# Attention scores by blocks of 8 tokens in four 32-column parts of the TensorE array, in a recommender tower on one core

## The chip, the cores and the metric

One Trainium2 chip, one of its cores. The metric is the time of one execution of the whole kernel on the device, in microseconds (us). The engines are named as the profile names them: PE is TensorE's matmuls, PEld its weight loads, DVE is VectorE, ACT is ScalarE, POOL is GpSimd.

## The reference

1024 samples go through two encoders (2048 to 2048 to 4 slots of 512, with layer norm and GELU), an attention over the 4 slots of each sample, an interaction stage and a small tower. The change is in the attention:

```python
ar = jnp.einsum('bhnd,bhmd->bhnm', qr, kr) + jnp.einsum('bhnd,bhmd->bhnm', qi, ki)
ai = jnp.einsum('bhnd,bhmd->bhnm', qi, kr) - jnp.einsum('bhnd,bhmd->bhnm', qr, ki)
mag = jnp.sqrt(ar ** 2 + ai ** 2 + 1e-08) * HD ** (-0.5)
w = jax.nn.softmax(mag, axis=-1)
out_r = jnp.einsum('bhnm,bhmd->bhnd', w, vr)
out_i = jnp.einsum('bhnm,bhmd->bhnd', w, vi)
```

Here b is the sample (1024), h one of 8 heads, n and m are slots (4), d is 64. So each sample needs only a 4 x 4 table of scores per head, twice (real and imaginary).

## The kernel before

The stage `attention` runs over 8 chunks of 128 samples. A chunk has T = 512 tokens (4 slots x 128 samples), held in G = 4 groups of 128 tokens; a group has the 4 slots of GB = 32 samples. Each chunk is done in two halves of 4 heads (`hh` 0 and 1). The order on each engine is written out by hand in a function `body`, and semaphores tie the engines together.

`qk_tile` and `v_tile` make the projections q, k and v on PE: each is 4 x 3 matmuls of 128 x 128 weights with 512 moving columns (three products of high and low halves). ACT (`take_even`) and DVE (`take_odd`, `take_v`) move them from the banks `proj` to SBUF. `ks` and `q2` hold k and q with real and imaginary parts stacked, group by group, so that the 128 tokens of a group lie side by side.

`scores` on PE, L938 to L949: for head h and group g, the group's 128 tokens of `ks` are the weights and its 2 x 128 columns of `q2` the moving operand. Two heads fill one bank `scp`. The result holds products of every sample of the group with every other; `take_scores` on DVE multiplies it by `mask` (the own sample of the 32) and sums 32 columns wide, which leaves 16 numbers per partition in `sc`. There are 8 such calls per half. `v_tile` takes its weights from `s_hi` and `s_lo` with a step of G = 4 tokens (`g:T:G`, L919 to L935), `qk_tile` from `wt_hi` and `wt_lo` side by side; in the trace the former carry the names `proj<-wt_hi,s_hi` (256 of each of three lines), the latter `proj<-s_hi,wt_hi` (512 of each). The scores' matmul is float32, and the trace shows two MATMUL records and two LDWEIGHTS for each one that the program issues.

Then `magnitudes` (DVE), a square root (ACT), `turn_magnitudes` (PE), `less_maximum` (DVE), the exponent (ACT), `normalize` (DVE), `turn_probabilities` (PE), `keep_turned` (DVE) and `expand` (POOL) make the softmax and spread it into the block matrices `pt`. `attend` on PE multiplies `v` with `pt`, one group a call, in two banks `avp`; ACT (`take_o`) and DVE (`take_o_low`) empty them.

On PE the first half's scores stand between the 8 v tiles of the chunk. The second half's scores stand after its q and k tiles, mixed with the 4 attends of the first half. The second half's 4 attends come after the next chunk's first q and k tiles, and then the v tiles start again. The line numbers below are those of the profile.

Of the kernel before, what the change touches and what calls it, by code (L numbers as in the profile page):

```python
# [27 lines left out]
ALU = mybir.AluOpType  # L28
ACT = mybir.ActivationFunctionType
AX_X = mybir.AxisListType.X  # L30

P = 128
B, IN, HID, D, N, H, OUT = 1024, 2048, 2048, 512, 4, 8, 512
# [7 lines left out]
CREDIT = 2  # L41
# [420 lines left out]

G = 4
GB = P // G
T = N * P
HH = H // 2

# [21 lines left out]
def attention(nc, sems, head, qkv_w, qk_bias, v_bias, ids, tables, st, s_dram, wo_w, int_w, o_dram):  # L489
    with ExitStack() as ctx:  # L490
        def sb(name, shape, dt=F32):
            return ctx.enter_context(nc.sbuf_tensor(name, shape, dt))
# [4 lines left out]
        def ps(name, shape):  # L497
            return ctx.enter_context(nc.psum_tensor(name, shape, F32))


        wt_hi = sb("wt_hi", [P, 6, DT, D], F32R)
        wt_lo = sb("wt_lo", [P, 6, DT, D], F32R)
        s_hi = sb("s_hi", [P, 2, DT, T], F32R)
        s_lo = sb("s_lo", [P, 2, DT, T], F32R)

        q2 = sb("q2", [P, HH, 2, T])
        ks = sb("ks", [P, HH, T])
        v = sb("v", [P, G, H, 2, HD])
        pt = sb("pt", [P, G * HH, P])
        o_out = sb("o_out", [P, 2, HH, T])  # L510
        o_low = sb("o_low", [P, 2, HH, T])
        masked = sb("masked", [P, 2, 16, GB])
        vb = sb("vb", [P, 2, D])
        ids_sb = sb("ids_sb", [P, CH, N], mybir.dt.int32)
        qkb = sb("qkb", [P, 4, DT])
        neg_b = sb("neg_b", [P, DT])
        ident = sb("ident", [P, P])
        mask = sb("mask", [P, GB])
        sc = sb("sc", [P, G, 2, 2, 2, N])
        sc_sq = sb("sc_sq", [P, G * HH, 2, N])  # L520
        mag2 = sb("mag2", [P, G * HH, N])
        mag = sb("mag", [P, G * HH * N])
        top = sb("top", [G * HH * N, GB])
        ex = sb("ex", [G * HH * N, N, GB])
        den = sb("den", [G * HH * N, GB])
        w_t = sb("w_t", [P, G * HH * N])
        tiny = sb("tiny", [P, 1])
        proj = [ps(f"proj{u}", [P, T]) for u in range(2)]
        scp = [ps(f"scp{u}", [P, T]) for u in range(2)]
        avp = [ps(f"avp{u}", [P, T]) for u in range(2)]  # L530
        tp = ps("tp", [P, T])
        R = G * HH * N

        halves = [x for t in (v[:, :, :, :, :].rearrange("p g h r d -> p (g h r d)"),
                              o_out[:, :, :, :].rearrange("p u h t -> p (u h t)")) for x in (t[:, 0:DT * D], t[:, DT * D:])]
# [16 lines left out]
        score_masked = sem("score_masked")  # L552
        score_out = sem("score_out")
# [4 lines left out]
        top_set = sem("top_set")  # L558
        less_top = sem("less_top")
# [12 lines left out]
        set_up = sem("set_up")  # L572

        block = ctx.enter_context(nc.Block())
# [63 lines left out]
        def _(pool):  # L638
# [12 lines left out]
            def expand(c, hh):  # L651

                pool.wait_ge(av_done, 8 * c + 4 * hh + CREDIT)
                pool.wait_ge(w_t_set, 2 * c + hh + 1)
                pool.tensor_tensor(pt[:, :, :].rearrange("p a (n b) -> p (a n) b", b=GB),  # L655
                                   w_t[:, :].unsqueeze(2).broadcast_to([P, R, GB]),
                                   mask[:, :].unsqueeze(1).broadcast_to([P, R, GB]), ALU.mult).then_inc(pt_set, 1)

# [103 lines left out]
        def _(dve):  # L762
# [1 line left out]
            dve.sem_inc(o_low_set, CREDIT)  # L764
            dve.sem_inc(score_out, CREDIT)
            dve.wait_ge(set_up, 2)
            dve.tensor_reduce(mask[:, :], ident[:, :].rearrange("p (m b) -> p b m", m=N), AX_X, ALU.add).then_inc(set_up, 1)

            def low_w(m):
                dve.wait_ge(w_hi_done, m + 1)  # L770
# [38 lines left out]

            def take_scores(c, hh, i):  # L810

                n = 16 * c + 8 * hh + i
                dve.wait_ge(score_done, n + 1)
                dve.tensor_tensor(masked[:, i % 2], scp[i % 2][:, :].rearrange("p (a b) -> p a b", b=GB),
                                  mask[:, :].unsqueeze(1).broadcast_to([P, 16, GB]), ALU.mult).then_inc(score_masked, 1)
                dve.wait_ge(score_masked, n + 1)
                dve.tensor_reduce(sc[:, i // 2, i % 2].rearrange("p h x n -> p (h x n)"), masked[:, i % 2],  # L817
                                  AX_X, ALU.add).then_inc(score_out, 1)

            def take_o_low(c, hh, g):  # L820
                dve.wait_ge(o_set, 8 * c + 4 * hh + g + 1 + CREDIT)
                dve.tensor_tensor(o_low[:, hh, :, g:T:G].bitcast(F32R), avp[g % 2][:, :].rearrange("p (h t) -> p h t", h=HH),
                                  o_out[:, hh, :, g:T:G], ALU.subtract).then_inc(o_low_set, 1)

            def magnitudes(n):
                dve.wait_ge(score_out, 8 * n + 8 + CREDIT)
                s = sc[:, :, :, :, :, :].rearrange("p g a h x n -> p (g a h) x n")
                dve.tensor_tensor(sc_sq[:, :, :, :], s, s, ALU.mult).then_inc(squared2, 1)
                dve.wait_ge(squared2, n + 1)
                dve.tensor_tensor(mag2[:, :, :], sc_sq[:, :, 0, :], sc_sq[:, :, 1, :], ALU.add).then_inc(mag2_set, 1)  # L830

            def less_maximum(n):
                dve.wait_ge(mag_turned, n + 1)
                turned = tp[0:R, 0:P]
                dve.tensor_reduce(top[:, :], turned.rearrange("p (m b) -> p b m", m=N), AX_X, ALU.max).then_inc(top_set, 1)
                dve.wait_ge(top_set, n + 1)
                dve.tensor_tensor(ex[:, :, :], turned.rearrange("p (m b) -> p m b", m=N),
                                  top[:, :].unsqueeze(1).broadcast_to([R, N, GB]), ALU.subtract).then_inc(less_top, 1)

            def normalize(n):  # L840
                dve.wait_ge(exp_set, n + 1)
# [3 lines left out]
                dve.wait_ge(den_inv, n + 1)  # L845
                dve.tensor_tensor(ex[:, :, :], ex[:, :, :], den[:, :].unsqueeze(1).broadcast_to([R, N, GB]),
                                  ALU.mult).then_inc(prob_set, 1)

            def keep_turned(n):
                dve.wait_ge(prob_turned, n + 1)  # L850
                dve.wait_ge(pt_set, n + CREDIT)
                dve.tensor_copy(w_t[:, :], tp[:, P:P + R]).then_inc(w_t_set, 1)  # L852

# [11 lines left out]
            def body(c, last):  # L865
                for i in range(8):
                    take_v(c, i)
                    take_scores(c, 0, i)
                magnitudes(2 * c)
                qk(c, 1, 2 * c)  # L870
                for i in range(8):
                    take_scores(c, 1, i)
                    if i % 2 == 0:
                        take_o_low(c, 0, i // 2)
                magnitudes(2 * c + 1)
                if not last:
                    qk(c + 1, 0, 2 * c + 1)
                else:
                    less_maximum(2 * c + 1)
                    normalize(2 * c + 1)  # L880
                    keep_turned(2 * c + 1)
                    low_wo(0)
                    low_wo(1)
                for g in range(G):
                    take_o_low(c, 1, g)
# [10 lines left out]
        def _(pe):  # L896
# [38 lines left out]
                last.then_inc(proj_done, 1)  # L935

            def scores(c, hh, i):
                g = i // 2  # L938
                n = 16 * c + 8 * hh + i
                if i == 0:  # L940

                    pe.wait_ge(odd_out, PER * c + qk_at[hh] + 8 + CREDIT)
                    pe.wait_ge(even_out, 16 * c + 8 * hh + 8 + CREDIT)

                pe.wait_ge(score_out, n - 1 + CREDIT)
                for a in range(2):
                    h = 2 * (i % 2) + a
                    last = pe.matmul(scp[i % 2][:, a * 2 * P:(a + 1) * 2 * P], ks[:, h, g * P:(g + 1) * P],  # L948
                                     q2[:, h, :, g * P:(g + 1) * P], start=a == 0, stop=a == 1, skip_group_check=True)  # L949
                last.then_inc(score_done, 1)  # L950

            def turn_magnitudes(n):
# [9 lines left out]
            def attend(c, hh, g):  # L962
                if g == 0:
                    pe.wait_ge(pt_set, 2 * c + hh + 1 + CREDIT)
                    pe.wait_ge(odd_out, PER * c + V0 + 8 + CREDIT)
                n = 8 * c + 4 * hh + g
                pe.wait_ge(o_low_set, n - 1 + CREDIT)
                for a in range(HH):
                    last = pe.matmul(avp[g % 2][:, a * P:(a + 1) * P],
                                     v[:, g, HH * hh + a].rearrange("p r d -> p (r d)"),  # L970
                                     pt[:, g * HH + a, :], start=a == 0, stop=a == HH - 1, skip_group_check=True)
                last.then_inc(av_done, 1)

            def qk(c, hh, n=None):
# [10 lines left out]
            def body(c, last):  # L985
                for i in range(8):
                    v_tile(c, i)
                    scores(c, 0, i)
                qk(c, 1, 2 * c)
                for i in range(8):  # L990
                    if i % 2 == 0:
                        attend(c, 0, i // 2)
                    scores(c, 1, i)
                if not last:
                    qk(c + 1, 0, 2 * c + 1)
                else:
                    turn_magnitudes(2 * c + 1)
                    turn_probabilities(2 * c + 1)
                for g in range(G):
                    attend(c, 1, g)  # L1000
# [874 lines left out]
```

## Time and profile before

| what | us |
|---|---|
| median of 3 runs | 3185.67 |
| range of the runs | 3185.35 to 3188.17 |
| the profiled execution | 3186.32 |
| its span, first to last instruction | 3184.2 |
| PE busy | 2963.8 (93%) |
| DVE busy | 1583.5 (50%) |

A group of rows names the instructions of one source line and shape, with the number of them, their busy time and the mean length of one. A matmul's length takes in its way through the array, so matmuls overlap: the distance between two starts, not the length, is what a matmul costs in a row of them. The attention's body runs from 1588 us to 2340 us of the span.

### The profile page before, as it was taken

What the parts mean: (1) busy time and instruction counts of PE and PEld (TensorE: products, weight loads), DVE (VectorE), ACT (ScalarE), POOL (GpSimd) and SP (SyncE); (2) the same over time, 40 slices, a digit from 0 to 9 for tenths busy, and PEclk for the clock granted to TensorE, in tenths of its full rate; (3) what the DMA queues carried; (4) which work ended last, traced back from release to release, by engine and by line L of the source; (5) the groups of instructions that cost most, each with busy time, mean ns of one, the idle gap of its engine ahead of it and who ended that gap; (6) DMA issues with size and microseconds to landing.
All of it is one profiled execution on the core that took longest, in us unless ns stands there. A gap on an engine that the chain in (4) does not pass through costs nothing. (4 is left out here: it accounts for less than half of the span.)

```text
span 3184.2 us, 39116 instructions
## 1 busy us (share of the span) xinstructions
PE 2963.8 (93%) x13344; PEld 2424.1 (76%) x13344; DVE 1583.5 (50%) x1812; ACT 1036.5 (33%) x1319; POOL 819.5 (26%) x346
## 2 busy tenths in 40 slices
PE   8999999999999999999799999999969999937998
PEld 7888788787888778788588888788848778724666
DVE  2135534312115535511266566666567777668870
ACT  3122423312212333421322333323344544411433
POOL 4444444344444444444330000000010110000000
PEclk9999999999999999999899999999989999968999
DMA  4232344544322234444422223232265454374310
GB/s 153 92 99 92 99 128 144 178 144 133 99 97 94 92 106 139 142 135 145 179 81 86 73 79 105 89 96 88 49 200 195 162 210 169 129 280 179 153 72 1
DMA packets 237764, 396.90 MB, mean 125 GB/s; under 512 B 16626, under 2 KB 153842, under 8 KB 227955
## 3 DMA queue, kind: packets, MB, share of 16 engines
q1 hardware_dynamic: 236658, 395.74, 37.7%
q8 instruction: 52, 0.85, 0.1%
q0 software_dynamic: 1024, 0.07, 0.1%
q14 instruction: 30, 0.24, 0.0%
HBM read 284.59 MB, written 111.15 MB: 124 GB/s over the span
## 5 line engine op out<-in xcount | busy, mean ns | idle before, releaser
L206 POOL TENSOR_TENSOR w_lo<-raw,w_hi 128x1024 fp32r<-128x1024 f32 x272 | 675.6, 2484 | 851.1 <-ACT w_hi L222 851.1
L416 PE MATMUL acc<-act_hi,w_hi 128*128 128x512 f32 x1664 | 652.9, 392 | 31.0 <-DVE act_lo L378 14.2
L418 PE MATMUL acc<-act_hi,w_lo 128*128 128x512 f32 x1664 | 649.6, 390 | 0.0
L417 PE MATMUL acc<-act_lo,w_hi 128*128 128x512 f32 x1664 | 649.5, 390 | 0.0
L222 ACT ACTIVATE w_hi<-raw 128x1024 fp32r<-128x1024 f32 x272 | 288.0, 1059 | 949.2 <-PE acc L418 936.4
L416 PEld LDWEIGHTS acc<-act_hi,w_hi 128*128 128x128 f32 x1664 | 313.8, 189 | 102.0 <-issue 17.1
L417 PEld LDWEIGHTS acc<-act_lo,w_hi 128*128 128x128 f32 x1664 | 313.8, 189 | 65.9 <-issue 1.0
L418 PEld LDWEIGHTS acc<-act_hi,w_lo 128*128 128x128 f32 x1664 | 313.6, 188 | 65.5
L326 DVE TENSOR_SCALAR stage<-acc,bias 128x512 fp32r<-128x512 f32 x64 | 47.8, 746 | 366.5 <-PE acc L418 366.0
L900 PE MATMUL proj<-s_hi,wt_hi 128*128 128x512 f32 x512 | 207.8, 406 | 20.1 <-DMA s_lo<-s_scratch 15.8
L655 POOL TENSOR_TENSOR pt<-w_t,mask 128x2048 f32<-128x2048 f32 x16 | 60.3, 3771 | 645.5 <-DVE w_t L852 645.5
L416 PE MATMUL acc<-hid_hi,w_hi 128*128 128x512 f32 x512 | 201.3, 393 | 6.0 <-POOL w_lo L206 6.0
L902 PE MATMUL proj<-s_hi,wt_lo 128*128 128x512 f32 x512 | 200.9, 392 | 0.0
L901 PE MATMUL proj<-s_lo,wt_hi 128*128 128x512 f32 x512 | 200.9, 392 | 0.0
L418 PE MATMUL acc<-hid_hi,w_lo 128*128 128x512 f32 x512 | 199.3, 389 | 0.0
L417 PE MATMUL acc<-hid_lo,w_hi 128*128 128x512 f32 x512 | 199.2, 389 | 0.0
L313 DVE TENSOR_SCALAR y_r<-acc,bias 128x512 f32 x32 | 24.0, 751 | 285.4 <-PE acc L418 285.4
L948 PE MATMUL scp<-q,ks 128*128 128x256 f32 x512 | 133.3, 385 | 22.6 <-DVE sc L817 21.3
L1297 PE MATMUL kps<-m_hi,a_hi 128*128 128x512 f32 x384 | 149.4, 389 | 0.0
L1298 PE MATMUL kps<-m_lo,a_hi 128*128 128x512 f32 x384 | 149.4, 389 | 0.0
L1299 PE MATMUL kps<-m_hi,a_lo 128*128 128x512 f32 x384 | 149.4, 389 | 0.0
L900 PEld LDWEIGHTS proj<-s_hi,wt_hi 128*128 128x128 f32 x512 | 97.0, 189 | 44.3 <-issue 18.8
(195 smaller groups left out, 4874.0 us busy)
## 6 DMA issues: line engine op xcount, KB each, us to landing
raw<-in_enc_w SPq DMA_DIRECT2D x272, 512.0 KB, 3.5
s_scratch<-stage SPq DMA_DIRECT2D x128, 256.0 KB, 4.4
s_hi<-s_scratch SPq DMA_DIRECT2D x16, 1024.0 KB, 4.8
s_lo<-s_scratch SPq DMA_DIRECT2D x16, 1024.0 KB, 6.8
o_scratch<-o_out SPq DMA_DIRECT2D x128, 128.0 KB, 2.4
o_scratch<-o_low SPq DMA_DIRECT2D x128, 128.0 KB, 2.4
head_o_hi<-o_scratch SPq DMA_DIRECT2D x16, 1024.0 KB, 8.3
head_o_lo<-o_scratch SPq DMA_DIRECT2D x16, 1024.0 KB, 10.3
```

Source lines behind the costliest of these rows:

```text
L206: pool.tensor_tensor(dst, raw[:, u, :], hi.bitcast(F32), ALU.subtract).then_inc(lo_done, 1)
L222: act.activation(dst, raw[:, u, :], ACT.Copy).then_inc(hi_done, 1)
L416: pe.matmul(acc[u][:, :], wh, hi[:, kk, :], start=kk == 0, stop=False)
L417: pe.matmul(acc[u][:, :], wh, lo[:, kk, :], start=False, stop=False)
L418: last = pe.matmul(acc[u][:, :], wl, hi[:, kk, :], start=False, stop=kk == KT - 1)
L900: pe.matmul(out, a_hi, b_hi, start=first, stop=False)
L901: pe.matmul(out, a_hi, b_lo, start=False, stop=False)
L902: return pe.matmul(out, a_lo, b_hi, start=False, stop=last)
L948: last = pe.matmul(scp[i % 2][:, a * 2 * P:(a + 1) * 2 * P], ks[:, h, g * P:(g + 1) * P], q2[:, h, :, g * P:(g + 1) * P], start=a == 0, st ...
L1297: pe.matmul(out, a_h, b_h, start=first, stop=False)
L1298: pe.matmul(out, a_h, b_l, start=False, stop=False)
L1299: return pe.matmul(out, a_l, b_h, start=False, stop=last)
```

## The change

A group is cut into J = 4 blocks of BB = 8 samples, that is 32 tokens, block j having every fourth token of the group from the j-th on. For each head, group and block the 32 tokens of `ks` are the weights of a matmul with 2 x 32 moving columns of `q2`, and its result goes to partitions 32j to 32j+31 of the bank, in the part of the array at column 32j. One call of `scores` now does two heads and all four groups and blocks, 32 matmuls, and fills a bank with 512 columns (64 sets of 8). There are 2 calls per half where there were 8. `take_scores` masks and sums 8 columns wide with a new mask `own`, and is also called twice per half. `less_maximum` reads its columns in the new order and writes `ex` in the old one. The second half's two calls now stand ahead of the first half's four attends on PE, and on DVE `magnitudes` stands ahead of the four `take_o_low`.

```diff
@@ -462,6 +462,8 @@
 G = 4
 GB = P // G
+BB = 8
+J = GB // BB
 T = N * P
 HH = H // 2
...
@@ -509,18 +513,19 @@
-        masked = sb("masked", [P, 2, 16, GB])
+        masked = sb("masked", [P, 2, SCORES, BB])
-        sc = sb("sc", [P, G, 2, 2, 2, N])
+        own = sb("own", [P, BB])
+        sc = sb("sc", [P, HH, G, 2, N])
-        top = sb("top", [G * HH * N, GB])
+        top = sb("top", [G * HH * N, J, BB])
@@ -764,7 +768,8 @@
-            dve.tensor_reduce(mask[:, :], ident[:, :].rearrange("p (m b) -> p b m", m=N), AX_X, ALU.add).then_inc(set_up, 1)
+            dve.tensor_reduce(mask[:, :], ident[:, :].rearrange("p (m b) -> p b m", m=N), AX_X, ALU.add)
+            dve.tensor_reduce(own[:, :], ident[:, :].rearrange("p (z b) -> p b z", b=BB), AX_X, ALU.add).then_inc(set_up, 1)
@@ -809,12 +814,12 @@
             def take_scores(c, hh, i):
-                n = 16 * c + 8 * hh + i
+                n = 4 * c + 2 * hh + i
                 dve.wait_ge(score_done, n + 1)
-                dve.tensor_tensor(masked[:, i % 2], scp[i % 2][:, :].rearrange("p (a b) -> p a b", b=GB),
-                                  mask[:, :].unsqueeze(1).broadcast_to([P, 16, GB]), ALU.mult).then_inc(score_masked, 1)
+                dve.tensor_tensor(masked[:, i], scp[i][:, :].rearrange("p (a b) -> p a b", b=BB),
+                                  own[:, :].unsqueeze(1).broadcast_to([P, SCORES, BB]), ALU.mult).then_inc(score_masked, 1)
                 dve.wait_ge(score_masked, n + 1)
-                dve.tensor_reduce(sc[:, i // 2, i % 2].rearrange("p h x n -> p (h x n)"), masked[:, i % 2],
+                dve.tensor_reduce(sc[:, 2 * i:2 * i + 2].rearrange("p h g x n -> p (h g x n)"), masked[:, i],
                                   AX_X, ALU.add).then_inc(score_out, 1)
             def take_o_low(c, hh, g):
@@ -832,10 +837,12 @@
             def less_maximum(n):
                 dve.wait_ge(mag_turned, n + 1)
                 turned = tp[0:R, 0:P]
-                dve.tensor_reduce(top[:, :], turned.rearrange("p (m b) -> p b m", m=N), AX_X, ALU.max).then_inc(top_set, 1)
+                dve.tensor_reduce(top[:, :, :], turned.rearrange("p (j m b) -> p j b m", m=N, b=BB), AX_X, ALU.max).then_inc(top_set, 1)
                 dve.wait_ge(top_set, n + 1)
-                dve.tensor_tensor(ex[:, :, :], turned.rearrange("p (m b) -> p m b", m=N),
-                                  top[:, :].unsqueeze(1).broadcast_to([R, N, GB]), ALU.subtract).then_inc(less_top, 1)
+                dve.tensor_tensor(ex[:, :, :].rearrange("p m (b j) -> p m b j", j=J),
+                                  turned.rearrange("p (j m b) -> p m b j", m=N, b=BB),
+                                  top[:, :, :].rearrange("p j b -> p b j").unsqueeze(1).broadcast_to([R, N, BB, J]),
+                                  ALU.subtract).then_inc(less_top, 1)
             def normalize(n):
                 dve.wait_ge(exp_set, n + 1)
@@ -865,14 +872,15 @@
             def body(c, last):
                 for i in range(8):
                     take_v(c, i)
-                    take_scores(c, 0, i)
+                    if i < 2:
+                        take_scores(c, 0, i)
                 magnitudes(2 * c)
                 qk(c, 1, 2 * c)
-                for i in range(8):
+                for i in range(2):
                     take_scores(c, 1, i)
-                    if i % 2 == 0:
-                        take_o_low(c, 0, i // 2)
                 magnitudes(2 * c + 1)
+                for g in range(G):
+                    take_o_low(c, 0, g)
                 if not last:
                     qk(c + 1, 0, 2 * c + 1)
                 else:
@@ -935,18 +943,20 @@
                 last.then_inc(proj_done, 1)
             def scores(c, hh, i):
-                g = i // 2
-                n = 16 * c + 8 * hh + i
+                n = 4 * c + 2 * hh + i
                 if i == 0:
-
                     pe.wait_ge(odd_out, PER * c + qk_at[hh] + 8 + CREDIT)
                     pe.wait_ge(even_out, 16 * c + 8 * hh + 8 + CREDIT)
                 pe.wait_ge(score_out, n - 1 + CREDIT)
                 for a in range(2):
-                    h = 2 * (i % 2) + a
-                    last = pe.matmul(scp[i % 2][:, a * 2 * P:(a + 1) * 2 * P], ks[:, h, g * P:(g + 1) * P],
-                                     q2[:, h, :, g * P:(g + 1) * P], start=a == 0, stop=a == 1, skip_group_check=True)
+                    h = 2 * i + a
+                    for g in range(G):
+                        for j in range(J):
+                            block = slice(g * P + j, (g + 1) * P, J)
+                            last = pe.matmul(scp[i][j * GB:(j + 1) * GB, (a * G + g) * 2 * GB:(a * G + g + 1) * 2 * GB],
+                                             ks[:, h, block], q2[:, h, :, block], start=a == 0 and g == 0,
+                                             stop=a == 1 and g == G - 1, skip_group_check=True, tile_position=(0, j * GB))
                 last.then_inc(score_done, 1)
             def turn_magnitudes(n):
@@ -968,7 +978,7 @@
                 for a in range(HH):
                     last = pe.matmul(avp[g % 2][:, a * P:(a + 1) * P],
                                      v[:, g, HH * hh + a].rearrange("p r d -> p (r d)"),
-                                     pt[:, g * HH + a, :], start=a == 0, stop=a == HH - 1, skip_group_check=True)
+                                     pt[:, a * G + g, :], start=a == 0, stop=a == HH - 1, skip_group_check=True)
                 last.then_inc(av_done, 1)
             def qk(c, hh, n=None):
@@ -985,12 +995,13 @@
             def body(c, last):
                 for i in range(8):
                     v_tile(c, i)
-                    scores(c, 0, i)
+                    if i < 2:
+                        scores(c, 0, i)
                 qk(c, 1, 2 * c)
-                for i in range(8):
-                    if i % 2 == 0:
-                        attend(c, 0, i // 2)
+                for i in range(2):
                     scores(c, 1, i)
+                for g in range(G):
+                    attend(c, 0, g)
                 if not last:
                     qk(c + 1, 0, 2 * c + 1)
                 else:
```

PE, the loop's body after the q and k tiles of the second half (scp are the scores' banks, avp those of attend). Before:

```order
L964 REGISTER_ALU
L967 ISA [waits odd_out,pt_set]
L969 MATMUL avp<-pt,v 128x128 [waits o_low_set]
L969 MATMUL avp<-pt,v 128x128 x3
L942 REGISTER_ALU
L943 REGISTER_ALU [waits odd_out]
L948 MATMUL scp<-q,ks 128x256 [waits score_out,even_out]
L948 MATMUL scp<-q,ks 128x256
L948 MATMUL scp<-q,ks 128x256 [waits score_out]
L948 MATMUL scp<-q,ks 128x256
L967 REGISTER_ALU
L969 MATMUL avp<-pt,v 128x128 [waits o_low_set]
```

Now:

```order
L948 REGISTER_ALU
L949 REGISTER_ALU [waits odd_out]
L951 REGISTER_ALU [waits even_out]
L957 MATMUL scp<-q,ks 32x64 [waits score_out]
L957 MATMUL scp<-q,ks 32x64 x31
L951 REGISTER_ALU
L957 MATMUL scp<-q,ks 32x64 [waits score_out]
L957 MATMUL scp<-q,ks 32x64 x31
L974 REGISTER_ALU
L977 ISA [waits odd_out,pt_set]
L979 MATMUL avp<-pt,v 128x128 [waits o_low_set]
L979 MATMUL avp<-pt,v 128x128 x3
L977 REGISTER_ALU
```

Eight calls of two times two matmuls of 128 x 256 have become two of 32 matmuls of 32 x 64; they no longer alternate with the attends, which follow one another.

DVE at the same place (masked and sc belong to the scores, o_low to the attends). Before:

```order
L813 REGISTER_ALU
L814 TENSOR_TENSOR masked<-scp,mask 128x512
L817 TENSOR_REDUCE sc<-masked 128x16
L821 ISA
L822 TENSOR_TENSOR o_low<-avp,o_out 128x512
L813 REGISTER_ALU
L814 TENSOR_TENSOR masked<-scp,mask 128x512
L817 TENSOR_REDUCE sc<-masked 128x16
L813 REGISTER_ALU
```

Now:

```order
L818 REGISTER_ALU
L819 TENSOR_TENSOR masked<-scp,own 128x512
L822 TENSOR_REDUCE sc<-masked 128x64
L818 REGISTER_ALU
L819 TENSOR_TENSOR masked<-scp,own 128x512
L822 TENSOR_REDUCE sc<-masked 128x64
L831 ISA
L833 TENSOR_TENSOR sc_sq<-sc 128x128
L835 TENSOR_TENSOR mag<-sc_sq 128x64
L826 ISA
L827 TENSOR_TENSOR o_low<-avp,o_out 128x512
L826 REGISTER_ALU
L827 TENSOR_TENSOR o_low<-avp,o_out 128x512
L826 REGISTER_ALU
L827 TENSOR_TENSOR o_low<-avp,o_out 128x512
```

The pair for the scores came 8 times with an o_low after every other one; now it comes twice, then the two operations of the magnitudes, then the o_low.

## Rows read from the trace of the kernel before

**Rows 1.** The page: busy time by engine, and granted clock by slice
```profile
PE 2963.8 (93%) x13344; PEld 2424.1 (76%) x13344; DVE 1583.5 (50%) x1812; ACT 1036.5 (33%) x1319; POOL 819.5 (26%) x346
...
PEclk9999999999999999999899999999989999968999
```

**Rows 2.** Windows: length, busy PE, PEld, DVE, ACT, POOL, then clock, DMA
```profile
1588.52:1638.29 49.77, 49.66 (x217) 43.99 (x215) 27.18 (x43) 9.46 (x14) 30.07 (x30) 1.00 0.16 44
1638.29:1652.60 14.31, 11.34 (x65) 9.33 (x64) 12.33 (x18) 6.31 (x6) 0.00 (x0) 1.00 0.38 148
...
1675.79:1681.01 5.22, 3.85 (x34) 3.64 (x32) 2.80 (x3) 3.37 (x4) 0.00 (x0) 1.00 0.00 0
1588.52:2340.00 751.48, 704.59 (x3269) 606.93 (x3267) 459.65 (x693) 243.14 (x309) 86.76 (x45) 0.99 0.32 92
```

**Rows 3.** Groups by line and shape: the work that the change touches
```profile
L948 PE MATMUL scp<-q,ks 128*128 128x256 f32 x512 | 133.3, 385 | 22.6 <-DVE sc L817 21.3 <-issue 0.5
...
L814 DVE TENSOR_TENSOR masked<-scp,mask 128x512 f32<-128x512 f32 x128 | 88.1, 688 | 22.1 <-PE scp L948 22.1
L817 DVE TENSOR_REDUCE sc<-masked 128x16 f32<-128x512 f32 x128 | 87.8, 686 | 4.4
...
L822 DVE TENSOR_TENSOR o_low<-avp,o_out 128x512 fp32r<-128x512 f32 x64 | 67.8, 1079 | 21.2 <-ACT o_out L734 21.2
```

**Rows 4.** Timeline (start, length, instruction): a v tile's end, scores, a v tile's start
```profile
1683.57 0.40 PE L901 MATMUL proj<-wt_lo,s_hi 128*128 128x512 f32 x1
1683.57 0.31 PEld L902 LDWEIGHTS proj<-wt_hi,s_lo 128*128 128x128 f32 x1
1683.80 0.39 PE L902 MATMUL proj<-wt_hi,s_lo 128*128 128x512 f32 x1
...
1684.03 1.02 PE L948 MATMUL scp<-q,ks 128*128 128x256 f32 x4
...
1684.70 0.60 PE L900 MATMUL proj<-wt_hi,s_hi 128*128 128x512 f32 x1
...
1685.14 0.40 PE L901 MATMUL proj<-wt_lo,s_hi 128*128 128x512 f32 x1
```

**Rows 5.** Timeline of PE: the second half's scores among four attends
```profile
1638.29 1.05 PE L969 MATMUL avp<-pt,v 128*128 128x128 f32 x8
...
1645.52 1.05 PE L969 MATMUL avp<-pt,v 128*128 128x128 f32 x8
...
1648.19 1.13 PE L948 MATMUL scp<-q,ks 128*128 128x256 f32 x4 [0.74 <-DVE sc L817]
1649.15 1.05 PE L969 MATMUL avp<-pt,v 128*128 128x128 f32 x8
...
1652.60 0.58 PE L900 MATMUL proj<-s_hi,wt_hi 128*128 128x512 f32 x1
```

**Rows 6.** Timeline of PE: four attends with no scores among them
```profile
1675.79 1.95 PE L969 MATMUL avp<-pt,v 128*128 128x128 f32 x16
1679.11 2.15 PE L969 MATMUL avp<-pt,v 128*128 128x128 f32 x16 [1.37 <-DVE o_low L822]
1681.01 0.60 PE L900 MATMUL proj<-wt_hi,s_hi 128*128 128x512 f32 x1
```

**Rows 7.** Groups by line and shape: weight loads (PEld)
```profile
L900 PEld LDWEIGHTS proj<-s_hi,wt_hi 128*128 128x128 f32 x512 | 97.0, 189 | 44.3 <-issue 18.8 <-DVE wt_lo L771 4.7
...
L900 PEld LDWEIGHTS proj<-wt_hi,s_hi 128*128 128x128 f32 x256 | 79.2, 309 | 4.8 <-issue 3.2
...
L954 PEld LDWEIGHTS tp<-ident,mag 128*64 128x64 f32 x32 | 3.2, 139 | 9.1 <-issue 5.3 <-ACT mag L746 3.8
```

**Rows 8.** Timeline of PE around a matmul with 64 columns of weights
```profile
1658.03 0.39 PE L902 MATMUL proj<-s_hi,wt_lo 128*128 128x512 f32 x1
1658.35 0.43 PE L954 MATMUL tp<-ident,mag 128*64 128x128 f32 x2
1658.71 0.50 PE L900 MATMUL proj<-s_hi,wt_hi 128*128 128x512 f32 x1
```

More of the change, by code:

```diff
@@ L498, in ps @@
             return ctx.enter_context(nc.psum_tensor(name, shape, F32))
+        R = G * HH * N
+        SCORES = 512 // BB
         wt_hi = sb("wt_hi", [P, 6, DT, D], F32R)
@@ L531, in attention @@
         tp = ps("tp", [P, T])
-        R = G * HH * N
         halves = [x for t in (v[:, :, :, :, :].rearrange("p g h r d -> p (g h r d)"),
@@ L825, in magnitudes @@
             def magnitudes(n):
-                dve.wait_ge(score_out, 8 * n + 8 + CREDIT)
-                s = sc[:, :, :, :, :, :].rearrange("p g a h x n -> p (g a h) x n")
+                dve.wait_ge(score_out, 2 * n + 2 + CREDIT)
+                s = sc[:, :, :, :, :].rearrange("p h g x n -> p (h g) x n")
                 dve.tensor_tensor(sc_sq[:, :, :, :], s, s, ALU.mult).then_inc(squared2, 1)
```

## The prediction

> **What bounds the kernel now.** I read the page first: PE is busy 93% of the span, DVE 50%, and the granted clock is near full in nearly all slices [rows 1]. So a change on DVE counts only where PE waits for DVE, and a change on PE counts in full. The attention's body takes 751 us for 8 chunks at a granted clock of 0.99, about 94 us each [rows 2]. The change touches two places in a chunk.
>
> In the first place, among the v tiles, PE is bound: 49.66 of 49.77 us are busy [rows 2]. There a call of scores is four MATMUL records, starting (1.02 - 0.385) / 3 = 0.21 us apart [rows 3, 4]. From the call's start to the next v tile's first matmul it is 0.67 us, and that matmul's successor comes 0.44 us later where the tile's others come 0.23 us apart [rows 4]: a call costs 0.67 + 0.20 = 0.87 us, and 8 calls 7.0 us.
>
> In the second place, 14.31 us from the first attend to the next q and k tile, PE is busy 11.3 us and DVE 12.3 us [rows 2]. The repeating piece is 3.63 us from one attend to the next [rows 5]. DVE has two mask-and-sum pairs and one o_low in it, 2 x (0.688 + 0.686) + 1.079 = 3.8 us by the means [rows 3]; PE waits 0.74 us in it for DVE [rows 5]. Here DVE sets the pace. What four attends cost without any scores stands in the trace too, after the next chunk's first q and k tiles: 5.22 us, with one wait for o_low in it [rows 2, 6].
>
> **The change, part by part.** DVE: 6 of 8 mask-and-sum pairs go in each of 16 halves, 96 x 1.374 = 132 us of DVE [rows 3]. The remaining ones still read 512 columns and I take them at the same price. Among the v tiles this is off the path. In the second place it removes the pace of 3.63 us, and the attends follow one another: 5.22 us. DVE then has two pairs and the magnitudes before its first o_low, under 3.5 us; PE needs at least two calls of scores, an attend, and then ACT's emptying of the bank comes first, so this is covered. If a call of scores fell below 1 us the cover would be gone and about 1 us a chunk would come back.
>
> PE: let S be what a new call costs. A chunk before paid 7.0 + 14.31; now it pays 2S + 2S + 5.22. So a chunk changes by 4S - 16.1 us, and **break-even is S = 4.0 us**. Everything hangs on S.
>
> A new call issues 32 matmuls of 32 weight columns and 64 moving columns. Each should be two records, as now (512 records for 256 issued) [rows 3], so 64 pairs of a load and a matmul, against 4 pairs. By columns alone: 256 take 0.21 us, so 64 take 0.053 us, and 64 pairs one after another are 3.4 us, just what the four calls they replace took on PE (4 x 0.87 = 3.5). The four parts of the array may go beyond that, the access patterns may take it away.
>
> The weights first. They are read with a step of 4 floats. The trace has this step in the v tiles' weights: a load of 128 columns takes 309 ns, against 189 ns for columns side by side, and 64 columns side by side take 139 ns [rows 7]. So a column costs (189 - 139) / 64 = 0.78 ns side by side and 0.94 ns more, 1.72 ns, with the step. 32 such columns are 0.055 us. A load starts where the matmul ahead of it starts (1683.57 and 1683.57) [rows 4], not earlier; the second record of a product can't then start before its own load is through. That makes 0.055 us a floor for the pair: 64 x 0.055 = 3.5 us.
>
> The moving columns have the same step. No row shows a moving operand with a step. From below it is free, 0.053 us; from the loads' price it is 64 x 1.72 = 0.110 us if each element is fetched once for the two passes of a record, and 0.220 us if it is fetched for each pass. I take 0.110, since the step's row is the nearest and says that a fetch with this step takes more than twice the time of one without.
>
> The Trainium skill (SBUF — State Buffer, the note on cachelines under Door 1: The DMA port swizzle) has a rule that speaks against this change: data lies in lines of 16 bytes, and accesses that each go to a new line lose speed; 4 floats are exactly one line. The trace agrees for the weights (309 against 189 ns); for moving data no row here shows it. By the rule the matmul's price is above 0.053 us; without it S would be near the floor.
>
> How far do the four parts overlap? The two records of one product use the same part, so they follow each other, 0.110 us apart. The next product is in another part; its matmul may start when its load is through, 0.055 us after the one before started. Then a product is 0.165 us and a pair 0.083. With no overlap a pair is 0.110. I take **0.09 us**, nearer the first, as the order of load and matmul in the rows allows it.
>
> Entering and leaving: two records with 64-column weights sit between two projections; 1658.71 - 1658.03 = 0.68 us, less one projection (0.23) and two matmuls of 128 columns (2 x 0.11, from 16 records in 1.95 us) leaves 0.24 us [rows 6, 8]. I charge it per call.
>
> S = 64 x 0.09 + 0.24 = 6.0 us. A chunk changes by 24.0 - 16.1 = +7.9 us, eight by **+64 us**. The profiled execution took 3186.3 us (0.6 above the median of the runs, 3185.7), so the forecast is 3250 us.
>
> Smaller parts at nothing: the extra mask is made once, a DVE operation in the preparation, while the projections' weights are still coming. The softmax chain's operations keep their sizes (64 x 128), and in all chunks but the last it runs behind the next q and k tiles; doubled prices of two of them would be 0.6 us in 23 us of cover [rows 2]. In the last chunk that cover is missing, where it would be 1 us once. POOL's and SP's work keeps its order; the o_low that SP's stores wait for end some 2S + 5 us after the stretch's start, about as before.
>
> **Rivals.** *The parts run side by side and the step costs nothing on top.* Then the loads and matmuls of neighbouring parts overlap and only the two records of a product follow each other, 0.053 us each: a pair is 0.027, S = 2.0 us, a chunk -8.1, in all -65 us: 3122 us. It decides as soon as a pair is under 0.059 us, (4.0 - 0.24) / 64. For it: a part of the array is free while its neighbour works, and the loads are a fourth as wide. Against it: the loads' step in the rows, and the floor. TensorEngine Tiling of the Trainium skill (Theoretical Speedup) gives up to 4 times for four column parts; TensorE: Matmul & The Clock Gate there (Part 3) has 2.38 times measured for three. No row here shows either. Chance 0.22.
>
> *The load is the limit.* Matmuls overlap so well that only the stepped loads count: 0.055 a pair, S = 3.76, a chunk -1.0, in all -8 us: 3178 us; with a little friction nothing changes. For it: the loads alone are in the trace. Chance 0.15, of which 0.05 a little faster, 0.08 no change, 0.02 slower.
>
> *The moving data is fetched for each pass.* A record 0.220, a product 0.275, a pair 0.138: S = 9.0, a chunk +20, in all +161 us: 3347 us. For it: 0.21 us for 256 columns is 0.83 ns a column, time enough for two fetches where 512 columns of one pass take 0.23 us [rows 4]. Chance 0.12.
>
> *The clock falls.* The granted clock is 1.00 in all of the first chunk's stretches [rows 2]. With a quarter of the array's columns at work for two calls in a row it might fall to the lower of its levels, 1.2 GHz, for the end of the scores and the attends behind them. Half of a 17 us stretch at half speed, on top of the forecast, adds some 8.6 us a chunk: 3319 us. For it: some slices near the kernel's end show less than full clock [rows 1]. Chance 0.06.
>
> **How the numbers follow.** The forecast, slower, has 0.45; its own range is 3230 (a pair of 0.08) to 3291 (0.11). A measurement of this kernel tells about 0.2%, 6 us, from no change. Slower: 0.45 + 0.12 + 0.06 + 0.02 = 0.65. Within 0.2%: 0.08. Faster: 0.22 + 0.05 = 0.27. The range goes down to the first rival and leaves the last two out, 0.18: 3120 to 3310 us.
>
> **What would show it.** In the new trace: 2048 MATMUL records of scp; their distance in a call (0.09 right, under 0.059 wrong in sign); LDWEIGHTS of 32 columns about 89 + 55 = 144 ns long (the fixed part is 189 - 128 x 0.78 = 89 ns); no wait of PE for sc; four attends at 5.2 us; DVE busy about 130 us less; the clock still 1.00. The prediction is wrong if parts overlap within a product's two records, or if stepped moving data costs nothing.

## The result and the profile after

The changed kernel takes 3141.93 us, median of 4 runs (3140.79 to 3143.3), against 3186.92 us for the kernel before, median of its 4 runs (3185.35 to 3194.37). The ratio is 0.9858, with a 95% interval of 0.9845 to 0.987: 45 us faster, where 64 us slower was forecast. The profiled execution took 3140.79 us with a span of 3139.0 us.

The page first: PE's busy time has fallen by 41 us and DVE's by 125 us, and PE still has 93% [rows 1].

```profile
PE 2922.5 (93%) x14880; PEld 2393.5 (76%) x14880; DVE 1458.2 (46%) x1621; ACT 1034.7 (33%) x1319; POOL 819.0 (26%) x346
...
PEclk9999999999999999999899999999979999968999
```

The groups by line and shape: the scores' matmuls and weight loads, and their two DVE operations [rows 3, 7]. There are 2048 matmul records, as forecast, but together they keep PE busy for 67 us where 512 records took 133. The loads are 140 ns long (144 was forecast from the step's price). DVE's two operations cost what they cost before, a quarter as often.

```profile
L957 PE MATMUL scp<-q,ks 128*32 128x64 f32 x2048 | 67.4, 302 | 8.0 <-DVE ks L807 8.0
...
L957 PEld LDWEIGHTS scp<-q,ks 128*32 128x32 f32 x2048 | 60.9, 140 | 15.6 <-issue 14.4 <-DVE ks L807 1.3
...
L819 DVE TENSOR_TENSOR masked<-scp,own 128x512 f32<-128x512 f32 x32 | 22.1, 692 | 46.5 <-PE scp L957 46.5
L822 DVE TENSOR_REDUCE sc<-masked 128x64 f32<-128x512 f32 x32 | 22.0, 687 | 1.1
```

A call among the v tiles, on PE's timeline [rows 4]. From the last projection's matmul to the next's first it is 2.42 us, less one distance of 0.23; the next tile's second matmul comes 0.23 us late (0.46 after its first instead of 0.23, as 1589.34 and 1589.80 show after the call before). So a call costs 2.4 us. The 64 records start (2.16 - 0.302) / 63 = 0.0295 us apart.

```profile
1589.34 0.63 PE L908 MATMUL proj<-wt_hi,s_hi 128*128 128x512 f32 x1
1589.80 0.40 PE L909 MATMUL proj<-wt_lo,s_hi 128*128 128x512 f32 x1
...
1592.15 0.40 PE L910 MATMUL proj<-wt_hi,s_lo 128*128 128x512 f32 x1
1592.48 2.16 PE L957 MATMUL scp<-q,ks 128*32 128x64 f32 x64
1594.57 0.62 PE L908 MATMUL proj<-wt_hi,s_hi 128*128 128x512 f32 x1
```

The second place, PE's timeline [rows 5, 6]: the last projection before it starts at 1634.46, so PE is free at about 1634.69; the next projection starts at 1645.31. That is 10.6 us against 14.3. In it two calls take 4.0 us and four attends 5.4 us, with a wait of 1.47 us for o_low, and there is a wait that was not there before: 1.02 us for the last ks.

```profile
1634.46 0.39 PE L910 MATMUL proj<-s_hi,wt_lo 128*128 128x512 f32 x1
1635.87 4.10 PE L957 MATMUL scp<-q,ks 128*32 128x64 f32 x128 [1.02 <-DVE ks L807]
1639.89 2.05 PE L979 MATMUL avp<-pt,v 128*128 128x128 f32 x16
1643.41 2.14 PE L979 MATMUL avp<-pt,v 128*128 128x128 f32 x16 [1.47 <-DVE o_low L827]
1645.31 0.48 PE L908 MATMUL proj<-s_hi,wt_hi 128*128 128x512 f32 x1
```

So a chunk gained 7.0 - 2 x 2.4 = 2.2 us in the first place and 14.3 - 10.6 = 3.7 us in the second, 5.9 us, and eight chunks 47 us; the profiled executions differ by 45.5 us.

The same call, seen in windows of about 0.12 us each. The counts in brackets are all instructions at work in a window, the ones that began earlier too: four matmuls in the first 0.13 us, then four more with each 0.12 us, and eight weight loads in the first window.

```profile
core 0: us, PE busy (x) PEld busy (x) DVE busy (x), PEclk, DMA share, GB/s
1592.47:1592.60 0.13, 0.12 (x4) 0.12 (x8) 0.00 (x0) 1.00 0.00 0
1592.60:1592.72 0.12, 0.12 (x8) 0.12 (x12) 0.00 (x0) 1.00 0.00 0
```

This is the picture that the experiments had to explain: four records begin nearly together, and the next four 0.118 us later (64 x 0.0295 / 16 rounds). 0.118 us is 64 columns at 1.84 ns.

### The profile page after: what moved, and what is told of

The parts are those of the page before. It is cut to its first block and busy times, and to the rows that moved or that the text cites. A ratio compares the mean times of both kernels' runs of the same rounds, so it can differ in the third digit from the quotient of the medians.

```text
span 3139.0 us, 41878 instructions
## 1 busy us (share of the span) xinstructions
PE 2922.5 (93%) x14880; PEld 2393.5 (76%) x14880; DVE 1458.2 (46%) x1621; ACT 1034.7 (33%) x1319; POOL 819.0 (26%) x346
## 5 line engine op out<-in xcount | busy, mean ns | idle before, releaser
L416 PE MATMUL acc<-act_hi,w_hi 128*128 128x512 f32 x1664 | 652.8, 392 | 28.8 <-DVE act_lo L378 14.4
L1308 PE MATMUL wops<-head_o_hi,head_wo_hi 128*128 128x512 f32 x256 | 103.2, 403 | 26.1 <-ACT a_raw L1176 13.5
```

Source lines behind the costliest of these rows:

```text
L416: pe.matmul(acc[u][:, :], wh, hi[:, kk, :], start=kk == 0, stop=False)
L1308: pe.matmul(out, a_h, b_h, start=first, stop=False)
```

## The experiments

After the result I held this theory: records are handed out in program order, but each of the four parts of the array works off a short line of its own. A record keeps its part busy for as long as its 64 stepped moving columns take, 0.118 us. The rivals: the weight loads set the round; a pair costs 0.03 us whatever it does; matmuls start strictly in program order. Ten kernels were run. Each was timed beside the kernel before, whose medians were 3186.5 to 3187.3 us, and the ratios are to it; a difference from the changed kernel (3141.93 us) compares medians of different sessions.

**Is it the parts?** The loops over block and group were swapped, so that four products in a row go to one part.

```diff
-                    for g in range(G):
-                        for j in range(J):
+                    for j in range(J):
+                        for g in range(G):
```

> The changed kernel with block j in the outer loop and group g in the inner one, so that four products in a row go to the same 32 columns of the array. Same result. Parts theory (four records run side by side because neighbouring products lie in different parts; a round of four lasts 0.118 us, the time of one record's 64 stepped moving columns): records in one part must follow each other, 64 x 0.118 = 7.6 us a call against 2.2 now, 32 calls, about +170 us: 3310 us. Issue theory (a pair costs 0.030 us whatever it does): no change, 3142 us.

3217.49 us, ratio to the kernel before 1.0095 (1.0078 to 1.0111): 76 us slower than the changed kernel. PE's timeline of a call:

```profile
1587.04 4.58 PE L957 MATMUL scp<-q,ks 128*32 128x64 f32 x64
1591.56 0.63 PE L908 MATMUL proj<-wt_hi,s_hi 128*128 128x512 f32 x1
```

The issue rival is out: the same 64 records with the same shapes now start (4.58 - 0.298) / 63 = 0.068 us apart. But the full 7.6 us is not reached either. From the first start to the last it is 4.58 - 0.30 = 4.28 us, about 36 rounds of 0.118: eight records of one part, of which the last four overlap with the first four of the next part, 8 x 4 + 4. This gave the line a length, four records, which I then used to forecast two more orders.

**Is the line four records long?** First, products alternate between two parts.

```diff
-                    for g in range(G):
-                        for j in range(J):
+                    for g, j in [(g, 2 * jp + x) for jp in range(J // 2) for g in range(G) for x in range(2)]:
```

> The changed kernel with the products ordered so that eight in a row alternate between two of the four parts. Same result. Theory (records are handed out in program order, but each part works off its own short line of about four records, so parts run independently): blocks of 16 records over two parts need 8 rounds each and overlap by 4, in all 4 + 4 x 4 = 20 rounds of 0.118 us = 2.4 us a call against 1.9, 32 calls, +16 us: 3158 us. Rival (matmuls start strictly in program order, so that the second record of a product holds up the next part): 32 rounds or more, 3.8 us a call, +60 us: 3203 us.

3155.7 us, ratio 0.9905 (0.9888 to 0.9921), where the line of four gave 3158 and strict order 3203. Then the block outermost, over both heads:

```diff
-                for a in range(2):
-                    h = 2 * i + a
-                    for g in range(G):
-                        for j in range(J):
+                for j in range(J):
+                    for a in range(2):
+                        h = 2 * i + a
+                        for g in range(G):
```

> The changed kernel with block j outermost, over both heads of a call: 16 records in a row go to one part. Same result. Theory of a line of about four records per part: 16 + 3 x 12 = 52 rounds of 0.118 us, 6.1 us a call against 1.9, +137 us: 3279 us. Rival that a record simply waits for the one ahead in its part and parts don't overlap in this order: 64 rounds, 7.6 us, 3325 us. Rival that the overlap comes from elsewhere: as same_part, 4.2 us a call, 3217 us.

3272.41 us in one run, where 3279 was expected. The two kernels' calls on PE's timeline, two_parts first:

```profile
1588.85 2.69 PE L957 MATMUL scp<-q,ks 128*32 128x64 f32 x64
```

```profile
1589.41 6.36 PE L957 MATMUL scp<-q,ks 128*32 128x64 f32 x64
1595.70 0.63 PE L908 MATMUL proj<-wt_hi,s_hi 128*128 128x512 f32 x1
```

The distances of records are (2.69 - 0.30) / 63 = 0.038 and (6.36 - 0.30) / 63 = 0.096 us. By the line of four they should be 20 and 52 rounds of 0.118 over 64 records, 0.037 and 0.096. Strict program order in starts was to give 0.059 and more for the first, and is out. Four orders of the same records fit one rule:

| order | rounds by the rule | 0.118 x rounds / 64, us | measured distance, us |
|---|---|---|---|
| parts in turn (the change) | 16 | 0.0295 | 0.0295 |
| two parts in turn | 20 | 0.037 | 0.038 |
| 8 records to a part | 36 | 0.066 | 0.068 |
| 16 records to a part | 52 | 0.096 | 0.096 |

The first and third lines served to find the rule, the second and fourth test it. A line shared by all parts is a rival that only the second tells apart: with five pending records in all, the same count gives 17, 29, 36 and 52 rounds, and 29 rounds would be 0.053 us a record where two_parts has 0.038. How the hardware keeps the line isn't seen in a trace.

The 0.118 us was so far only four times the distance in the changed kernel. part_deep shows it by itself, since there a call begins with records of one part alone. The scores' matmuls at work in its first four windows of 0.12 us (a record is 0.30 us long):

```profile
core 0: us, PE busy (x), PEclk, DMA share, GB/s
1589.41:1589.53 0.12, 0.12 (x1) 1.00 0.00 0
1589.53:1589.65 0.12, 0.12 (x2) 1.00 0.00 0
1589.65:1589.77 0.12, 0.12 (x3) 1.00 0.00 0
1589.77:1589.89 0.12, 0.12 (x3) 1.00 0.00 0
```

One record starts per 0.12 us with one part at work, and four with four parts.

**What sets the 0.118 us?** `q2` and `ks` were stored block by block when they leave PSUM, so that a block's 32 tokens lie side by side: both, only `q2` (moving), only `ks` (weights). The edit for both (`take_odd` alike):

```diff
-                src = proj[i % 2][0:HD, :].rearrange("p (t g) -> p g t", g=G)
+                src = proj[i % 2][0:HD, :].rearrange("p (t j g) -> p g j t", g=G, j=J)
...
-                    return x.rearrange("p (g t) -> p g t", g=G)
+                    return x.rearrange("p (g j t) -> p g j t", g=G, j=J)
...
-                                             ks[:, h, block], q2[:, h, :, block],
+                                             ks[:, h, near], q2[:, h, :, near],
```

with `near = slice(g * P + j * GB, g * P + (j + 1) * GB)`.

> The changed kernel, but q2 and ks are stored block by block when they leave PSUM, so that the 32 tokens of a block lie side by side for both operands. Same result. If stepped reads set the round of four records (parts theory with the step's price), the round falls from 0.118 to about 0.055 us, a call from 2.2 to 1.2 us: 32 x 1.0 = 32 us less, 3110 us. If the pair's 0.030 us is an issue limit, nothing changes: 3142 us. If the writes with the new order cost ACT or DVE more, it shows in their means (0.683 and 0.756 us).

> As near_both, but only q2 (the moving operand) is stored by blocks; ks keeps the step of 4. Theory that the moving columns set the round: as near_both, 3110 us. Rival that the weight loads set it (32 columns at 1.72 ns, 0.055 us each, two after each other a round): unchanged, 3142 us.

> As near_both, but only ks (the weights) is stored by blocks; q2 keeps the step of 4. Theory that the moving columns set the round: unchanged at 0.118 us, 3142 us, though the loads get 0.03 us shorter. Rival that the weight loads set it: 3110 us.

Measured: both 3109.11 us (ratio 0.9754, 0.9738 to 0.977), moving alone 3114.29 us (0.9765, 0.9749 to 0.9782), weights alone 3139.0 us (0.9847, 0.9831 to 0.9864). The groups of the three, in this order:

```profile
L958 PE MATMUL scp<-q,ks 128*32 128x64 f32 x2048 | 33.6, 220 | 8.0 <-DVE ks L807 8.0
...
L958 PEld LDWEIGHTS scp<-q,ks 128*32 128x32 f32 x2048 | 29.8, 110 | 15.5 <-issue 14.2 <-DVE ks L807 1.3
```

```profile
L960 PE MATMUL scp<-q,ks 128*32 128x64 f32 x2048 | 37.5, 228 | 8.0 <-DVE ks L809 8.0
L960 PEld LDWEIGHTS scp<-q,ks 128*32 128x32 f32 x2048 | 34.2, 147 | 15.5 <-issue 14.2 <-DVE ks L809 1.3
```

```profile
L960 PE MATMUL scp<-q,ks 128*32 128x64 f32 x2048 | 64.7, 296 | 8.0 <-DVE ks L809 8.0
L960 PEld LDWEIGHTS scp<-q,ks 128*32 128x32 f32 x2048 | 57.8, 127 | 15.5 <-issue 14.3 <-DVE ks L809 1.3
```

The moving operand carries nearly all of it: its layout alone cuts the matmuls' busy time from 67.4 to 37.5 us, that of the weights alone to 64.7. A call with both is 1.10 us long, one with the moving operand alone 1.24 and one with the weights alone 2.05, against 2.16 in the changed kernel (below in this order, the first with the projection behind it):

```profile
1594.19 1.10 PE L958 MATMUL scp<-q,ks 128*32 128x64 f32 x64
1595.22 0.63 PE L908 MATMUL proj<-wt_hi,s_hi 128*128 128x512 f32 x1
...
1592.80 1.24 PE L960 MATMUL scp<-q,ks 128*32 128x64 f32 x64
...
1594.71 2.05 PE L960 MATMUL scp<-q,ks 128*32 128x64 f32 x64
```

(1.10 - 0.219) / 63 = 0.0140 us, a round of 0.056 us, where a quarter of a 256-column record would be 0.053. So with the step a moving column costs 1.84 ns instead of 0.87; the weights' step is in the first figure too, but a call is only 0.11 us shorter without it. The writes in the new order cost what the old ones did: DVE's `ks` 756 ns and ACT's 682, against 756 and 683. That accesses which each go to a new line of 16 bytes are slower is what the Trainium skill says (SBUF — State Buffer, the note on cachelines under Door 1: The DMA port swizzle), and by these runs it holds for TensorE's moving operand, 0.118 us a round against 0.056. The forecast of the price was right; what four parts make of it was not.

**What is the new wait worth?** PE waits for ks ahead of the scores and for o_low among the attends. The scores were put between the second and the third attend (on DVE alike, with two `take_o_low` ahead of the two `take_scores`).

```diff
+                for g in range(2):
+                    attend(c, 0, g)
                 for i in range(2):
                     scores(c, 1, i)
-                for g in range(G):
+                for g in range(2, G):
                     attend(c, 0, g)
```

> The changed kernel with the second half's two scores calls between the first half's second and third attend (on DVE the first two o_low ahead of the scores' mask and sum). Same result. In the changed kernel PE waits about 1.0 us a chunk for the last ks to be written before the scores, and 1.4 us for o_low among the attends. Theory that the two waits cover each other in this order: about 10.5 us from the last projection to the next fall to 4 x 0.89 + 2 x 2.05 = 7.7 us, 8 chunks, 22 us less: 3120 us. Rival: DVE's later mask and sum holds up the third and fourth attend, and nothing is gained: 3142 us.

3122.12 us, ratio 0.9798 (0.9781 to 0.9814): 20 us less than the changed kernel, 22 were expected. In the second chunk's stretch nothing is left to wait for:

```profile
1725.44 1.95 PE L981 MATMUL avp<-pt,v 128*128 128x128 f32 x16
1727.31 4.15 PE L959 MATMUL scp<-q,ks 128*32 128x64 f32 x128
1731.39 2.05 PE L981 MATMUL avp<-pt,v 128*128 128x128 f32 x16
```

The same order in the kernel before, as a test of whether the order alone would have done it:

> The kernel before, with 128 x 256 score matmuls, in the order of attends_first: two attends, the eight scores calls, two attends. Same result. Theory (there the stretch is paced by DVE's eight mask-and-sum pairs and needs the narrow sums to gain): two o_low and eight pairs come first, 4.4 + 6 x 1.37 + 0.9 + 1.8 = 15.3 us against 14.2, 8 chunks, +9 us: 3195 us. Rival (the order alone brings what attends_first brought over the changed kernel, 20 us): 3167 us.

3198.52 us, ratio 1.0037 (1.0024 to 1.0049): slower by 12 us, where 9 were expected. Of these, 0.8 us a chunk are the longer stretch (15.2 us against 14.4), and in three chunks the granted clock fell after a wait of 2.0 us or a little more (2.06 us, and then 0.63 over the 4.6 us from 1839.00), which cost about 1 us each. The calls there come every 1.32 us, with PE waiting for DVE's sum:

```profile
1646.90 1.13 PE L950 MATMUL scp<-q,ks 128*128 128x256 f32 x4 [0.19 <-DVE sc L817]
1648.22 1.13 PE L950 MATMUL scp<-q,ks 128*128 128x256 f32 x4 [0.19 <-DVE sc L817]
```

So the order alone doesn't pay in the kernel before; with a quarter of the DVE work it does.

**Both improvements together:**

> near_both and attends_first together. Same result. The scores' two calls take 1.9 us, so the piece is 4 x 0.89 + 1.9 = 5.5 us, if the third attend (earliest 3.4 us after the first by ACT 1.1 and DVE 1.1) is not held up, against 9.3 in near_both: 8 x 3.8 = 30 us less, 3080 us. Rival: DVE has 2 o_low, two mask-and-sum pairs and two more o_low, 7.6 us in 5.5, and the next projections wait: 3095 us.

3094.91 us, ratio 0.9712 (0.9696 to 0.9728), the fastest kernel here, but 14 us under near_both instead of 30. The rival's number, 3095, came true without its cause: between the first and the last chunk nothing waits for DVE, and the piece is 5.6 us as expected (5.5). The second chunk:

```profile
1723.02 1.99 PE L960 MATMUL scp<-q,ks 128*32 128x64 f32 x128
1724.95 2.05 PE L982 MATMUL avp<-pt,v 128*128 128x128 f32 x16
1726.75 0.48 PE L910 MATMUL proj<-s_hi,wt_hi 128*128 128x512 f32 x1
```

Part of the miss was my arithmetic: near_both's piece is 8.6 us, not 9.3, so 24 us were left to gain. The rest lies in the first chunk and the last, where PE stalls without a wait that the profile names. The first chunk, and a window over what follows (0.50 is the granted clock):

```profile
1635.26 1.99 PE L960 MATMUL scp<-q,ks 128*32 128x64 f32 x128
1637.19 0.38 PE L982 MATMUL avp<-pt,v 128*128 128x128 f32 x1
1641.05 2.24 PE L982 MATMUL avp<-pt,v 128*128 128x128 f32 x15 [3.49 <-issue]
1642.95 0.77 PE L910 MATMUL proj<-s_hi,wt_hi 128*128 128x512 f32 x1
...
1642.95:1645.65 2.70, 2.70 (x8) 2.12 (x8) 2.15 (x2) 2.57 (x3) 0.00 (x0) 0.50 0.02 6
```

The stalls sum to 5.9 us over the two chunks, and the clock is at half behind the first of them. Measured from one chunk's second place to the next, near_both and near_first take 85.3 and 82.35 us in each of the five chunks that follow the first, 3.0 us gained. The first takes 86.0 and 87.8 us, 1.8 lost. From the seventh chunk's second place to the first matmul of the next stage it is 127.6 and 126.5 us, 1.1 gained where two chunks should give 6. So the two ends cost 4.8 and 4.9 us, and 24 - 9.7 is the 14 us by which the medians differ (the profiled executions differ by 12).

The stall is 0.5 and 1.2 us in the first chunk of near_both and attends_first: the faster PE runs through its records, the longer it is. The profile has a DMA queue that it calls instruction, and one 16 KB packet of it is in flight in the stall:

```profile
q8 instruction: 1, 0.02, 1.6%
```

It ends at 1639.60, and PE goes on 1.45 us later. In near_both, near_moving and attends_first the packet ends 1.40, 1.46 and 1.41 us before PE goes on, in the last chunks of near_first and attends_first 1.44 and 1.28 us, and from 1700 to 2160 us, in the chunks between, near_first has no such packet. That fits PE waiting for its instructions where code runs for the first time; no experiment moved the packet to test it.

**How much cover does DVE have?** Each mask multiplication was done three times into the same buffer, with waits between.

> The changed kernel with each mask multiplication on DVE done three times into the same buffer. Same result; it adds 32 x 2 x 0.69 = 44 us to DVE. Theory (among the v tiles DVE is covered; in the second place the first o_low can start about 6.3 us after the scores begin, and DVE reaches it after 6.0 us now, 8.2 us with the extra work): 1.9 us a chunk, +15 us: 3157 us. Rival 1, DVE is off the path altogether: 3142 us. Rival 2, every DVE microsecond counts: 3186 us.

3172.41 us, ratio 0.9953 (0.9936 to 0.997): 30 us slower than the changed kernel, twice the expected 15. The wait for o_low grew as expected, from 1.47 to 3.35 us, 1.9 us a chunk. Most of the other half is the clock. Windows over the two calls, the wait, the last two attends and the tiles behind them:

```profile
core 0: us, PE busy (x) PEld busy (x) DVE busy (x) ACT busy (x) POOL busy (x), PEclk, DMA share, GB/s
1638.19:1644.35 6.16, 6.16 (x144) 5.77 (x144) 3.75 (x6) 0.77 (x1) 0.00 (x0) 1.00 0.91 338
1644.35:1647.70 3.35, 0.00 (x1) 0.00 (x0) 3.21 (x7) 1.23 (x2) 0.00 (x0) 0.96 0.02 10
1647.70:1651.30 3.60, 3.60 (x17) 3.56 (x18) 1.29 (x2) 1.11 (x2) 0.00 (x0) 0.56 0.02 5
1651.30:1675.00 23.70, 23.60 (x108) 18.95 (x107) 12.77 (x20) 12.48 (x17) 3.65 (x1) 1.00 0.39 89
```

The granted clock is 1.00 over the scores, and 0.56 after 3.35 us in which PE did nothing: the 16 attend records take 3.53 us instead of 2.14, another 1.4 us a chunk. Most of that stretch ran at the lower level, 1.2 GHz. The wait and the slower attends are 8 x 3.3 = 26 of the 30 us; the rest lies outside this stretch. In the changed kernel the wait is 1.47 us and the granted clock from 1639.89 to 1645.31 is 1.00.

## Why the prediction was wrong

**What bounds the kernel** was right: PE, with DVE setting the pace only in the second place. mask_thrice and before_order both show that DVE counts there.

**The break-even** (a chunk changes by 4S - 16.1 us, so S = 4.0 us) was nearly right. With the measured S of 2.4 and 2.0 us it gives 2 x 2.4 + 2 x 2.0 - 16.1 = -7.3 us a chunk; measured is -5.9. Most of the difference is the wait for ks (1.0 us a chunk, 8.0 us in all; with the time around it PE starts the scores 1.18 us after it is free), which the prediction did not see although the change puts the attends behind the scores: before, the first attend stood between the last k tile and the scores and covered it.

**The price of the step** was nearly right. I took 0.110 us for a record of 64 stepped columns, fetched once; it is 0.118, and near_moving shows that it is the step's.

**The step that failed** is "How far do the four parts overlap?". It said that the second record of a product holds up the next part, so that a product is 0.165 us and a pair 0.083, and took 0.09. The order of loads and matmuls in the rows of before was read as a rule for the queue, but there all records use the whole array, and those rows can't show what happens when they don't. Measured is 0.0295 us a pair, three times less, with all four parts at work: 64 x 0.06 = 3.9 us a call, 32 calls, 124 us. With the start of the scores behind ks (8 x 1.18 = 9 us), entering and leaving (3 us) and the attends (2 us) this turns +64 into -46; the rows gave -47. The floor of 0.055 us for a stepped load fell in the same way: eight loads are at work in the first 0.13 us of a call.

**Entering and leaving** was too small among the v tiles, 2.4 - 64 x 0.0295 = 0.5 us a call, not 0.24, and too large in the second place, where two calls in a row paid 4.0 - 128 x 0.0295 = 0.2 us together; a chunk pays 1.3 us against 0.96. **DVE** was right: 132 us less forecast, 125 measured. The four attends took 5.4 us, not 5.22. **The clock** stayed at 1.00 over the scores.

**The first rival** came closest: 3122 us by parts side by side, at 0.027 us a pair. Its number is 20 us off, and it came that near for a reason that is half wrong: it had the step cost nothing and two of four parts at work. In fact the step costs double and all four parts work, and the two cancel. The rule of the Trainium skill that stood beside it (TensorEngine Tiling, Theoretical Speedup) is up to 4 times, and the runs agree: one record per 0.12 us with one part at work in part_deep, four per 0.118 us in the changed kernel. It had a chance of 0.22 where the nearest rows, all from whole-array work, were given more weight than they could bear. The measured 3142 us lies inside the stated range, 3120 to 3310, but only because the range was drawn down to this rival; the forecast itself had the sign wrong.

## What to carry to other kernels

Small matmuls in different parts of the array ran four at a time here, even where float32 puts two records of one part behind each other, as long as neighbouring products went to different parts; with long runs in one part, and with the step in the operands, the kernel was slower than with whole-array matmuls (3217 and 3272 us against 3187). Lay the moving operand side by side where it is written: the step of 16 bytes cost twice the time, and the engines that wrote the new layout took no longer. When a reordering takes work from between a producer and its reader, look for what that work was hiding; moving two attends back was worth 20 us.

## What was unexpected of the hardware

Records of later products start as if up to four records could be pending in a part that is busy: 36 rounds instead of 64 with 8 records to a part, 52 with 16. A PE idle of 3.35 us was followed by a granted clock of 0.56 for the next 3.6 us, one of 1.47 us was not, and of the eight waits of about 2.0 us in before_order three were. And in near_first the first pass through a chunk stalled PE for 3.49 us behind a packet of the instruction queue, though the profile names nothing that it waited for.
